# Selective-scan kernel: products with B on GpSimd for five states, three buffers for products with C, taps spread by TensorE, softplus in wide operations

## The diff under test

GpSimd makes the product with B for states 4, 7, 9, 12 and 14 (before: 5, 8, 11, 14). `Hc` has three buffers, and TensorE sums state 15 ahead of state 14. The taps are loaded as one row, and TensorE spreads them over the partitions with two products against a row of ones; the small columns of `wa` are loaded ahead of, and apart from, those of x. The convolutions are opened behind dt, B and C. Three of the operations behind softplus run once over both halves, and the last addition too. There are 4 fillers at the start (before: 9) and 9 ahead of the first sum (before: 14). GpSimd does its two groups of small products in the other order. Declarations of semaphores and banks' names are left out here.

```diff
@@ -35,8 +35,9 @@
 INNER = HALVES * P
 TAPS = 4
 ROW_GROUPS = (0, 2, 8, 16)
-POOL_STATES = (5, 8, 11, 14)
+POOL_STATES = (4, 7, 9, 12, 14)
 POOL_LEAD = 3
+SUM_ORDER = tuple(range(NSTATE - 2)) + (NSTATE - 1, NSTATE - 2)
 DVE_STATES = tuple(n for n in range(NSTATE) if n not in POOL_STATES)
 RANK = 8
 
@@ -170,9 +171,9 @@
 
 FOLD_BANK = (4, 6, 7, 6)
 FILL = {
-    "start": 9, "a_norm": 1, "skip": 4, "y_out": 1, "turn_b": 10, "routes": 0, "turn_l": 7, "load_r": 6,
+    "start": 4, "a_norm": 1, "skip": 4, "y_out": 1, "turn_b": 10, "routes": 0, "turn_l": 7, "load_r": 6,
     "keys": 0, "queries": 0, "out": 1, "up": 0, "down": 0, "turn1": 1, "turn_y": 2, "turn2": 1, "turn_x": 2, "gelus":
-    0, "scan": 14}
+    0, "scan": 9}
 
 FILL_AT = {
     ("routes", -1, 0): 1, ("turn_b", -1, 1): 1, ("load_r", -1, 0): 6, ("leaf_sum", -1, 1): 2, ("keys", 0, 0): 1,
@@ -231,7 +232,7 @@
             rows = halves(name, copies)
             return [rows[:, r * HALVES:(r + 1) * HALVES, :] for r in range(copies)]
 
-        Dbu, DbuP, Hs, Hc = ring("Dbu", 2), ring("DbuP", 2), ring("Hs", 3), ring("Hc", 2)
+        Dbu, DbuP, Hs, Hc = ring("Dbu", 2), ring("DbuP", 2), ring("Hs", 3), ring("Hc", 3)
         Bsb = sbuf("Bsb", len(POOL_STATES) * S).rearrange("p (n s) -> p n s", s=S)
 
         def product_of(n):
@@ -339,9 +340,9 @@
         def _(sync):
             sync.dma_start(X[:, :, 0:D], x.rearrange("(t p) d -> p t d", p=P)).then_inc(x_in, 16)
             sync.dma_start(Cs[:, CS["ident"]], const[:, CS["ident"]]).then_inc(ident_in, 16)
-            first = slice(WA["x"].start, WA["dskip"].stop)
-            sync.dma_start(Wa[:, first], wa[:, first]).then_inc(wx_in, 16)
-            sync.dma_start(Wa[:, WA["tap"]], wa[:, WA["tap"]]).then_inc(tap_in, 16)
+            small = slice(WA["bc"].start, WA["dskip"].stop)
+            sync.dma_start(Wa[:, small], wa[:, small]).then_inc(ws_in, 16)
+            sync.dma_start(Wa[:, WA["x"]], wa[:, WA["x"]]).then_inc(wx_in, 16)
             sync.dma_start(Wa[:, WA["z"]], wa[:, WA["z"]]).then_inc(wz_in, 16)
             head, tail = slice(CS["quarter"].start, CS["centre"].stop), slice(CS["centre"].stop, CS_W)
             sync.dma_start(Cs[:, head], const[:, head]).then_inc(head_in, 16)
@@ -355,7 +356,7 @@
             for i, (n0, n1) in enumerate(zip(ROW_GROUPS, ROW_GROUPS[1:])):
                 src = bc_rows[1:2, n0:n1, :].rearrange("r n s -> r (n s)").broadcast_to((P, (n1 - n0) * S))
                 sync.dma_start(Crow[:, n0:n1, :].rearrange("p n s -> p (n s)"), src).then_inc(rows_in[i], 16)
-                for j in ((0, 1), (2, 3), ())[i]:
+                for j in ((0, 1), (2, 3), (4,))[i]:
                     b_row = bc_rows[0:1, POOL_STATES[j], :].broadcast_to((P, S))
                     sync.dma_start(Bsb[:, j, :], b_row).then_inc(b_rows_in[j // 2], 16)
             sync.dma_start(Cs[:, tail], const[:, tail]).then_inc(const_in, 16)
@@ -399,29 +400,28 @@
             for t in range(TILES):
                 rstd_of_variance(in_var, in_rstd, t + 1, t)
 
+            pool.wait_ge(a_normed, TILES)
+            for t in range(TILES):
+                pool.tensor_tensor(X[:, t, 0:D], X[:, t, 0:D], mv[:, t, 0:1].broadcast_to((P, D)), ALU.subtract).then_inc(d_diag, 1)
             pool.wait_ge(head_in, 16)
-            pool.wait_ge(wx_in, 16)
+            pool.wait_ge(ws_in, 16)
             for h in range(HALVES):
                 pool.tensor_tensor(DiagD[:, tile(h)], quarter, Wa[:, WA["dskip"]][:, h:h + 1].broadcast_to((P, P)),
                                    ALU.mult).then_inc(d_diag, 1)
-
-            pool.wait_ge(a_normed, TILES)
-            for t in range(TILES):
-                pool.tensor_tensor(X[:, t, 0:D], X[:, t, 0:D], mv[:, t, 0:1].broadcast_to((P, D)), ALU.subtract).then_inc(d_diag, 1)
 
             for n in range(NSTATE - 1):
                 if n in ROW_GROUPS:
                     pool.wait_ge(rows_in[ROW_GROUPS.index(n)], 16)
                 pool.wait_ge(scanned, n + 1)
-                if n >= 2:
-                    pool.wait_ge(hc_used, n - 1)
-                pool.tensor_tensor(Hc[n % 2], Hs[n % 3], Crow[:, n:n + 1, :].broadcast_to((P, HALVES, S)),
+                if n >= 3:
+                    pool.wait_ge(hc_used, n - 2)
+                pool.tensor_tensor(Hc[n % 3], Hs[n % 3], Crow[:, n:n + 1, :].broadcast_to((P, HALVES, S)),
                                    ALU.mult).then_inc(hc_ready, 1)
                 if n + POOL_LEAD + 1 in POOL_STATES:
                     state = n + POOL_LEAD + 1
                     j = POOL_STATES.index(state)
                     if j % 2 == 0:
-                        pool.wait_ge(b_rows_in[j // 2], 32)
+                        pool.wait_ge(b_rows_in[j // 2], 32 if j < 4 else 16)
                     if j >= 2:
                         pool.wait_ge(scanned, POOL_STATES[j - 2] + 1)
                     pool.tensor_tensor(DbuP[j % 2], Dtu, Bsb[:, j:j + 1, :].broadcast_to((P, HALVES, S)), ALU.mult).then_inc(dbu_pool, 1)
@@ -472,18 +472,19 @@
                 act.wait_ge(ready, count)
                 act.activation(sq[:, t, :], rows, ACT.Square, scale=ROOT, accum_out=ss[:, t:t + 1]).then_inc(done, 1)
 
+            act.dma_start(Wa[0:1, WA["tap"]], wa[0:1, WA["tap"]]).then_inc(tap_in, 16)
             act.dma_start(Wt[0:RANK, :], wt).then_inc(wt_in, 16)
             act.dma_start(Cb[0:1, :], cb).then_inc(cb_in, 16)
             act.preload_act_table_set("natural_log_exp_and_others")
             act.wait_ge(dt_w, 1)
             act.copy(Wdt, bank[2][:, 0:INNER]).then_inc(dt_wc, 1)
-            act.wait_ge(wx_in, 16)
+            for t in range(TILES):
+                act.wait_ge(a_turned, t + 1)
+                act.copy(Xt[:, TAPS - 1 + t * P:TAPS - 1 + (t + 1) * P], bank[t][:, 0:P]).then_inc(a_rows, 1)
+            act.wait_ge(ws_in, 16)
             own.put(act.activation(Aneg, Wa[:, WA["alog"]], ACT.Exp))
             own.settle()
             own.put(act.mul(Aneg, Aneg, -1.0))
-            for t in range(TILES):
-                act.wait_ge(a_turned, t + 1)
-                act.copy(Xt[:, TAPS - 1 + t * P:TAPS - 1 + (t + 1) * P], bank[t][:, 0:P]).then_inc(a_rows, 1)
             for h in range(HALVES):
                 act.wait_ge(dt_done, h + 1)
                 act.activation(Ab[:, h, :], bank[2 + 4 * h][:, 0:S], ACT.Abs, bias=Wa[:, WA["b_dt"]][:, h:h + 1]).then_inc(abs_exp_ln, 1)
@@ -657,39 +658,34 @@
                                   ALU.mult).then_inc(a_normed, 1)
             own.put(dve.tensor_copy(mean0, mv))
             own.settle()
+            dve.wait_ge(wx_in, 16)
+            taps = "p (k c) -> p k c"
+            for side in range(2):
+                dve.wait_ge(taps_spread, side + 1)
+                pair = slice(2 * side * INNER, 2 * (side + 1) * INNER)
+                dve.tensor_tensor(Wk[:, pair].rearrange(taps, k=2), Wa[:, WA["x"]].unsqueeze(1).broadcast_to((P, 2, INNER)),
+                                  bank[(5, 7)[side]].rearrange(taps, k=2), ALU.mult).then_inc(conv_w, 1)
             dve.wait_ge(a_rows, TILES)
             for r in range(2):
                 dve.memset(Da[r][:, :, 0:1], 0.0).then_inc(da_zero, 1)
-            dve.wait_ge(wx_in, 16)
-            dve.wait_ge(tap_in, 16)
-            taps = "p (k c) -> p k c"
-            for side in range(2):
-                pair = slice(2 * side * INNER, 2 * (side + 1) * INNER)
-                dve.tensor_tensor(Wk[:, pair].rearrange(taps, k=2), Wa[:, WA["x"]].unsqueeze(1).broadcast_to((P, 2, INNER)),
-                                  Wa[:, WA["tap"]][:, pair].rearrange(taps, k=2), ALU.mult).then_inc(conv_w, 1)
+            dve.wait_ge(ws_in, 16)
 
             def positive_part(h):
                 dve.wait_ge(abs_exp_ln, h + 1)
                 dve.tensor_scalar(Dt[:, h, :], bank[2 + 4 * h][:, 0:S], Wa[:, WA["b_dt"]][:, h:h + 1], 0.0, ALU.add,
-                                  ALU.max).then_inc(dt_parts[h], 1)
-
-            def add_lost_digits(h):
-
-                dve.wait_ge(abs_exp_ln, HALVES + h + 1)
-                dve.tensor_scalar(Hi[:, h, :], Ex[:, h, :], 1.0, -1.0, ALU.add, ALU.add).then_inc(dt_parts[h], 1)
-                dve.wait_ge(dt_parts[h], 2)
-                dve.tensor_tensor(Hi[:, h, :], Ex[:, h, :], Hi[:, h, :], ALU.subtract).then_inc(dt_parts[h], 1)
-                dve.wait_ge(dt_parts[h], 3)
-                dve.tensor_tensor(Dt[:, h, :], Dt[:, h, :], Hi[:, h, :], ALU.add).then_inc(dt_parts[h], 1)
+                                  ALU.max).then_inc(dt_parts, 1)
 
             for h in range(HALVES):
                 positive_part(h)
-            for h in range(HALVES):
-                add_lost_digits(h)
-            for h in range(HALVES):
-                dve.wait_ge(abs_exp_ln, 2 * HALVES + h + 1)
-                dve.wait_ge(dt_parts[h], 4)
-                dve.tensor_tensor(Dt[:, h, :], Dt[:, h, :], Lg[:, h, :], ALU.add).then_inc(dt_ready, 1)
+            dve.wait_ge(abs_exp_ln, 2 * HALVES)
```

(48 more changed lines are left out.)

## The computation

```python
proj = jnp.einsum('bld,od->blo', x, W_in)
x_s, z, B_s, C_s, dt = jnp.split(proj, ...)
xc = causal_depthwise_conv(x_s, conv_w) + conv_b     # 4 taps, 256 channels
x_s = _silu(xc)
dt = jax.nn.softplus(jnp.einsum('blr,dr->bld', dt, W_dt) + b_dt)
A = -jnp.exp(A_log)
def step(h, inp):                                    # over the 256 tokens
    dt_t, u_t, b_t, c_t = inp
    dA = jnp.exp(dt_t[..., None] * A)
    h = dA * h + dt_t[..., None] * b_t[:, None, :] * u_t[..., None]
    y = jnp.einsum('bdn,bn->bd', h, c_t)
    return (h, y)
y = _selective_scan(x_s, dt, A, B_s, C_s, D)         # ... + u * D
out = residual + (y * _silu(z)) @ W_out.T
```

## The kernel as it stood

| | |
|---|---|
| median of 3 runs | 162.32 us (161.99 to 162.4) |
| profiled execution, its time | 163.25 us |
| its span on the slowest core (core 0) | 161.4 us (all cores: 156.0 to 161.4) |
| PE busy | 145.6 us (90%) |
| DVE busy | 91.9 us (57%) |
| ACT busy | 72.8 us (45%) |
| POOL busy | 69.3 us (43%) |

### Profiler output for the unedited kernel

The page is one execution under the profiler, slowest core; times in us unless marked ns, Lnnn a source line. Parts: engine busy times, 40 slices in busy tenths (PEclk is TensorE's granted clock), DMA queues, the critical chain, the costliest instruction groups (busy, mean ns, idle before and its releaser), DMA issues.

```text
span 161.4 us, 2810 instructions; the slowest of 8 cores (156.0 to 161.4 us)
## 1 busy us (share of the span) xinstructions
PE 145.6 (90%) x1005; PEld 93.2 (58%) x1018; DVE 91.9 (57%) x246; ACT 72.8 (45%) x240; POOL 69.3 (43%) x104
## 2 busy tenths in 40 slices
PE   7999999999999989989989998899989998979970
PEld 2356654444526655457655666567656666469960
DVE  1246799799975563455535474346536464325583
ACT  3128544556670546453533452352533453366830
POOL 2340045899991531242553251523452253642412
PEclk9999999999999999999999999999999999999997
DMA  3950464999910000000000000000000000000001
GB/s 68 204 180 8 71 193 120 313 326 327 407 70 0 0 0 4 0 0 0 4 0 0 4 0 2 0 2 4 4 0 0 0 0 4 0 0 0 4 0 33
DMA packets 3535, 9.49 MB, mean 59 GB/s; under 512 B 401, under 2 KB 1985, under 8 KB 3266
## 3 DMA queue, kind: packets, MB, share of 16 engines
q1 hardware_dynamic: 3504, 9.30, 19.1%
q10 hardware_dynamic: 18, 0.02, 0.0%
HBM read 9.15 MB, written 0.16 MB: 58 GB/s over the span
## 4 chain that ended last, share of the span: by engine, by line
PE 61%; POOL 14%; DVE 8%; issue 6%; ACT 5%; DMA 4%; SPq 1%; POOLq 0%; DVEq 0%
PE psum L908 55%; POOL Hc L418 5%; POOL hr L457 4%; DMA Wa<-wa 4%; PE psum L1021 4%; DVE Ht L752 2%; POOL rs L386 2%; ACT sq L473 2%; ACT Ft L613 2%; PE psum L1110 1%; POOL ex L463 1%; POOL DbuP L427 1%; DVE Hn L748 1%; ACT L615 1%; DVE hv L837 1%
## 5 line engine op out<-in xcount | busy, mean ns | idle before, releaser
L908 PE MATMUL psum<-idle 128*128 128x512 bf16 x109 | 32.9, 396 | 1.5 <-DVE idle L651 1.0
L386 POOL TENSOR_TENSOR rs<-ss,mhalf 128x1 f32<-128x1 f32 x28 | 15.3, 548 | 33.5 <-ACT sq L473 33.5
L418 POOL TENSOR_TENSOR Hc<-Hs,Crow 128x512 f32<-128x512 f32 x15 | 18.8, 1269 | 13.2 <-DVE Hs L720 10.7
L457 POOL TENSOR_TENSOR hr<-hv,mhalf 128x8 f32<-128x8 f32 x8 | 13.2, 1647 | 16.9 <-DVE hv L837 16.9
L908 PE MATMUL psum<-Ht,Wl 128*128 128x128 f32 x112 | 18.5, 293 | 1.7 <-DVE Ht L752 1.4
L908 PEld LDWEIGHTS psum<-idle 128*128 128x128 bf16 x122 | 12.5, 106 | 11.5 <-issue 4.1
L908 PE MATMUL psum<-Hc,Cs 128*128 128x512 f32 x32 | 17.0, 627 | 0.7 <-POOL Hc L418 0.5
L512 ACT ACTIVATE psum<-Dt,Aneg 128x255 f32<-128x255 f32 x32 | 13.9, 469 | 7.9 <-DVE Hs L720 7.9
L908 PEld LDWEIGHTS psum<-Ht,Wl 128*128 128x128 f32 x112 | 14.3, 190 | 5.4 <-DVE Ht L752 4.2
L720 DVE TENSOR_TENSOR_SCAN Hs<-psum,Dbu 128x512 f32<-128x512 f32 x12 | 14.2, 1212 | 0.0
L473 ACT ACTIVATE sq<-psum 128x129 f32<-128x129 f32 x22 | 6.1, 279 | 16.2 <-PE psum L908 16.0
(11 more groups left out here) (197 smaller groups left out, 273.3 us busy)
## 6 DMA issues: line engine op xcount, KB each, us to landing
Wl<-wl SPq DMA_DIRECT2D x4, 705.0 KB, 18.7
Wd<-wd SPq DMA_DIRECT2D x1, 1092.0 KB
Crow<-bc_rows SPq DMA_DIRECT2D x1, 1024.0 KB, 14.4
Crow<-bc_rows SPq DMA_DIRECT2D x1, 768.0 KB, 10.0
Cs<-const SPq DMA_DIRECT2D x1, 679.0 KB, 15.3
Wa<-wa SPq DMA_DIRECT2D x1, 512.0 KB, 6.9
Bsb<-bc_rows SPq DMA_DIRECT2D x4, 128.0 KB, 10.2
Wb<-wb SPq DMA_DIRECT2D x1, 384.5 KB, 6.9
```

The lines of the kernel that those rows point to most:

```text
L386: pool.tensor_tensor(rs[:, t:t + 1], ss[:, t:t + 1], mhalf[:, 0:1], ALU.pow).then_inc(done, 1)
L418: pool.tensor_tensor(Hc[n % 2], Hs[n % 3], Crow[:, n:n + 1, :].broadcast_to((P, HALVES, S)), ALU.mult).then_inc(hc_ready, 1)
L457: pool.tensor_tensor(hr[:, t, :], hv[:, t, :], mhalf, ALU.pow).then_inc(head_rstd, 1)
L908: return pe.matmul(dst, weights, rows, start=start, stop=stop, skip_group_check=shared)
```

## Expected

It took the scan to be bound by three engines in turn, GpSimd nearly full, and its start by TensorE's convolutions. Scan -1.9 us plus head +0.7 us made -1.2 us: 161.1 us, range 159.5 to 162.7.

## On the chip

Run time went up by 1.6%.

| | before | after |
|---|---|---|
| median | 162.33 us (161.99 to 162.40, 4 runs) | 165.53 us (163.37 to 165.57, 4 runs) |
| profiled execution: time, span of the slowest core | 163.25 us, 161.4 us | 165.54 us, 163.7 us |
| spans of the 8 cores in it | 156.0 to 161.4 us | 161.1 to 163.7 us |
| second tanh starts, slowest core | 18.21 us | 21.86 us |
| first product with B starts, slowest core | 19.54 us | 23.19 us |

The changed kernel is slower: ratio 1.0156, 95% interval 1.0104 to 1.0208. That is clear of no change; whether it is more or less than 2% is not settled. The interval is wide because one of the four runs took 163.37 us; in it no core's span was above 161.6 us, in the three others the slowest core's span was 163.7 us.

What follows compares the result with a forecast made beforehand.

Steps and rivals of the forecast that it cites:

- The head: the step that failed: Head, up to the second convolution's end, where VectorE starts the scan: the spread taps lengthen this path, charged 0.7 us.
- The push itself: Head, TensorE: the second spread, behind the transposes, delays the convolutions by about 1.4 us at the slow early pace.
- The way to the other side that it named: Strongest way to no gain: full spread cost, fewer fillers leave TensorE slow, head loses 2.2 us; 162.9 us in all.
- Its other half: Scan part of that same way to no gain: GpSimd's product with B for state 4 waits for its rows.
- The scan: right in kind, too large by 0.5 us: State scan, up to 51 us: fewer waits and an earlier last sum give back about 1.9 us.
- GpSimd's part: Scan, GpSimd: fewer fillers, three buffers and a filled pause end it about 1.4 us earlier, despite 1.3 us added.
- Summing state 15 ahead of state 14: End of the scan: one TensorE product instead of two stands behind GpSimd's last, gaining about 0.5 us.
- The softplus in wide operations: Head: claimed to be off the path on which VectorE waits to start the scan; no size given.

Runs made afterwards that it cites:

- the fast variant: The changed kernel with both tap spreads contracting over 128 rows (127 zeros) instead of one, and six start fillers instead of four: 160.17 us, ratio 0.9885.

## Afterwards

### Why the prediction was wrong

It forecast 161.1 us (159.5 to 162.7) as a gain of 1.9 us in the scan less 0.7 us in the head. Measured: 165.53 us against 162.33, 1.0156 times the time before.

**The main cause.** The two products with which TensorE spreads the taps contract over one row only, and such products, however busy they keep TensorE, delay the moment at which it leaves its slow pace, 1.2 GHz, and can throw it back to it. In the changed kernel TensorE works without a pause from 1 us on, and still the sixteen instructions of the convolutions, 5.30 us before, take 3.78 + 3.77 us on the slowest core, which reaches the tanh behind them at 21.86 instead of 18.21 us. The proof is one pair of kernels that differ in nothing but the rows of those two products: over 128 rows (127 of them zeros) 160.17 us, over one row 166.49 us. A second sign needs no comparison of kernels: with nine fillers at the start of the changed kernel the pace had doubled on seven cores by 5.5 us, and on six of them it fell back within or right behind the second one-row spread, between 7.8 and 9 us (granted clock 0.50 from 10 to 12 us on one of them), while TensorE was busy without a pause; with the spreads over 128 rows no core fell back. The Trainium skill, in "TensorE: Matmul & The Clock Gate", Part 1, says that the default state is throttled and that activity releases it; the runs agree that TensorE starts at the lower level (nine fillers of 512 columns in 4.02 us at the start, in 2.13 us later), and they add that being busy in the profile was not enough: TensorE's busy share was full while it stayed slow.

**The head: the step that failed.** The prediction let the second spread push the convolutions back by 1.4 us "at the slow early pace; part of it falls in the later, faster stretch, so I charge 0.7 us". The push itself was sized well: the first convolution began 0.33 us later (12.87 to 13.20 us), and the opening that now stands between the two convolutions adds 1.15 us (16.91 to 18.06 us), 1.5 us together. But it was paid in full, and the larger term was not in the sum: the convolutions' sixteen instructions took 2.2 us more, because they ran at the slow pace to the end. The prediction took the moment at which the pace doubles for fixed, where the trace of before had it (between 15 and 16 us on its slowest core). It isn't: it hangs on what TensorE has done, and it differs from core to core and from execution to execution. In the changed kernel the pace doubled at about 16.5 to 17.5 us on six cores and after 21 us on two (with the same head and the old scan, on four cores between 12 and 13 us). The head lost 3.65 us on the slowest core, not 0.7, and even that is little: it is measured from core 0 of the kernel before, whose second tanh started at 18.21 us, while on its seven other cores it started at 16.74 us or earlier. That the loss is larger shows in the times: the whole head part of the change, put on the old scan, makes the kernel 5.1 us slower (167.00 against 161.89 us).

**The way to the other side that it named** (spreads paid in full, and fewer fillers leaving TensorE slow for longer: head +2.2 us, 162.9 us) had the right effect, a head that loses time because TensorE stays slow, with the wrong cause and too small a size. With the nine fillers put back at the start the kernel was slower still, 167.54 us: the fillers stand in the path at the slow pace on the slowest core. Its other half, GpSimd waiting for the rows of state 4, was 0.34 us on the slowest core of the kernel that has the scan part alone, and nothing in the changed kernel.

**The scan: right in kind, too large by 0.5 us.** Forecast 1.9 us, measured 31.30 - 29.93 = 1.37 us between the first product with B and the gate. GpSimd's part was better than forecast: its stretch shrank by 27.0 - 25.1 = 1.9 us (forecast 1.4) in spite of 1.3 us more of work. The end was worse. Summing state 15 ahead of state 14 was to save 0.5 us; but with a third buffer VectorE's last product with C no longer waits, and this product, which reads two tiles in SBUF, now runs beside GpSimd's last one and takes 1.60 us instead of 0.69, and TensorE, which must now sum state 15 first, waits 0.65 us for it. From GpSimd's last product to the gate it is 53.12 - 50.39 = 2.7 us, before 50.84 - 48.66 = 2.2 us, so this term was a loss of 0.5 us where a gain of 0.5 us was forecast. The Trainium skill, "GPSIMD Engine Reference", Specifications, says that GpSimd's interfaces to SBUF are shared with VectorE, with contention where a VectorE instruction has two SBUF inputs; the trace agrees, 1.60 against 0.69 us, and VectorE's products with an operand in PSUM did not grow (0.66 to 0.69 us with GpSimd busy beside them). With 1.37 us won and 3.65 us lost the sum is +2.3 us, which is what lies between the two profiled executions.

**On the old head the scan part gave less**, 161.32 against 161.96 us, 0.6 us. On six cores its stretch is the same 29.9 to 30.0 us, but on the two slowest the rows of C landed late, and GpSimd waited 1.28 and 1.01 us for them. In the changed kernel, whose head is longer, GpSimd waits for no rows of C on any core.

**The softplus in wide operations** was off the path, as forecast: in the changed kernel VectorE waits for the second tanh 3.96 us, and from that tanh to the first product with B it takes 1.33 us before and after.

What stays open: how many rows are enough, and why the pace doubles at such different moments on cores with the same work. The openings of the convolutions are one-row products too and were one-row in the fast variant, and TensorE held its full pace through them there; how much of such work it bears was not tried.

### What to carry to other kernels

A product of TensorE that contracts over one row costs the time of its columns and doesn't help to bring the engine to its full pace, nor to hold it; early in a kernel, where the pace has not doubled yet or only just, give such a product zeros in the other rows (here 6.3 us between the two forms) or keep it out. Where the metric is the slowest of 8 cores, look at all cores' early stretches, since the moment at which the pace doubles differs between cores of one execution by several microseconds. Before moving an elementwise product with two SBUF inputs on VectorE, see what GpSimd does at that time.

### What the runs showed of the hardware

- The granted clock of the profile was 1.00 in stretches where products of one form took twice as long as later (128x256, eight instructions: 3.78 us and 2.00 us). These stretches lay ahead of the first doubling. Once the pace had doubled and fell back, the row showed it: 0.50 from 10 to 12 us with nine fillers at the start. So the pace of a head is read from the durations of one form, and the granted clock only behind the first doubling.
- TensorE fell back to its slow pace without a pause: with nine fillers at the start and the one-row spreads behind them, on six of eight cores between 7.8 and 9 us.
- Rows of zeros count: the fillers, and 127 rows of the spreads over 128 rows, are zeros, and with them the pace doubled before 9.7 us on every core.
- In one execution of one kernel (nine fillers at the start) the second tanh starts at 14.46 us on one core and at 21.92 us on another; what differs between them in the head is when the pace doubled (within the fillers on the one, behind 19 us on the other).
- An elementwise product on VectorE with both inputs in SBUF took 1.60 us beside a GpSimd product, and 0.69 us without one beside it.
